# All eight one-hots of a pair of sum units on VectorE, and the pair's local numbers at the start of VectorE's step

## The chip, the cores and the metric

One Trainium2 chip, and the kernel runs on one of its cores. Time is device time in microseconds (us) of that core. The kernel before takes 5183.4 us, the median of three runs (5182.38 to 5206.27).

## What is computed

Two layers of message passing on a graph of 6250 nodes and 206250 edges, each node with 128 features, all in fp32. The change touches the first layer alone. With `src`, `dst` the ends of an edge (sorted by `dst`):

```python
h = x @ W_in2f
Wij = (ssp(edge_attr @ W_f1 + b_f1) @ W_f2 + b_f2) * edge_weight[:, None]   # ssp = softplus - log 2
x_ij = h[dst] * Wij                                                        # one message for each edge
agg = segment_sum(x_ij, src, num_segments=6250)                            # summed by the other end
x1 = layernorm(x + ssp(agg @ W_o1 + b_o1) @ W_o2 + b_o2)
```

The second layer is an attention over the same edges (a softmax over the edges of a node, a gather of `x1[src]`, a sum by `dst`), then norms.

## The kernel before, in words

The work is done in stages, one after the other: a prologue (tables, and the order of the edges by `src`), **messages**, **sum_messages**, the first layer's output, attention, the second layer's output.

**messages** makes the messages of all edges in the order of `dst` and scatters them to a DRAM array, where they lie in the order of `src`. It runs 427 steps of 4 tiles of 128 edges (53 bodies of a loop, each of 8 steps, which I call u0 to u7, and a rest). Each engine runs its own stream of instructions and they meet only at semaphores. In step i:

- TensorE (PE) makes the second filter layer of unit i-4 (`second_filter`, L1241 and L1244), transposes unit i-1 (L1213, L1216), makes the first filter layer and the gather of h by one-hots of unit i-2 (`first_filter`, L1225 and L1233). `ps_hdst`, which L1233 writes, is a single buffer: L1233 waits until ScalarE has copied the unit before out of it (L1346).
- ScalarE (ACT) runs the three parts of softplus of unit i-3 (L1335, L1340, L1352), the copy of `ps_hdst` (L1346), and the copies of the transposes of unit i-1 (L1327, L1329).
- VectorE (DVE) runs `rows_of` (L1087, L1088, even steps), `product` of unit i-4 (L1101, which waits for `second_filter` of the same step), `classify` (L1068 to L1075, in even steps, for two units), `softplus` of unit i-3 (L1094), which the next step's `second_filter` waits for.
- GpSimd (POOL) scatters the 4 tiles of a unit, with one indirect DMA each (L1381), as soon as `product` is done. It may lie up to 8 steps behind.
- SyncE (SP) issues the loads.

**The sums.** `segment_sum` takes the scattered messages in units of 512 rows (4 chunks of 128). Two units are a pair. For a pair, SP loads the rows (`load_pair`, L864), DVE subtracts the unit's first node from the node numbers that are carried in the last column (`locate_pair`, L873, the local numbers), eight one-hots of 128x128 are made of these, PE multiplies them with the messages (`total_pair`, L917, 8 fp32 products, which the trace lists as 16), and DVE adds the two results to `sums` (`add_pair`, L895). Of the eight one-hots, DVE makes six (`classify_pair`, L883, a comparison with a row of numbers), and ACT makes the last of each unit in two instructions (`classify_last`: L904 Square of the difference, L907 Relu of one minus it).

Sums of messages that are already scattered are made inside **messages**: the six steps u0, u1, u2, u4, u5, u6 of a body (`HOST`) each host one pair, in bodies 14 to 23 and 28 to 52 (`SUM_BODIES`), 210 pairs in all (tiles named `_early`). In a hosted step DVE runs, behind `softplus`, `add_pair` of the pair two before, `locate_pair` and `classify_pair` of this pair; ACT runs `classify_last` of this pair at the end of its step; PE runs `total_pair` of the pair one before at the end of its step. In bodies 14 to 26 the same loop also ranks edges, with two more DVE instructions in each even step (L1110, L1115).

The 96 pairs that are left are made in the stage **sum_messages** (tiles named `_late`), where DVE runs `locate_pair`, `classify_pair`, `add_pair` pair by pair, with nothing else on any engine but `classify_last`, `total_pair` and the loads.

The order in `pair_step` is written by hand; a stage with lag 0 acts on this step's pair, with lag 2 on the pair two before.

Of the kernel before, what the change touches and what calls it, by code (L numbers as in the profile page):

```python
# [6 lines left out]
ACT = mybir.ActivationFunctionType  # L7
AX = mybir.AxisListType

P = 128  # L10
# [10 lines left out]
STEP = 4  # L21
# [711 lines left out]
def wait(eng, sem, value):  # L733

    if not isinstance(value, int) or value > 0:
        eng.wait_ge(sem, value)
# [101 lines left out]
class Sums:  # L838


    def __init__(self, nc, ctx, t, where, ring):
        def sb(name, shape, dt=F32):
            return ctx.enter_context(nc.sbuf_tensor(f"{name}_{where}", shape, dt))

        def sem(name):
            return ctx.enter_context(nc.semaphore(f"{name}_{where}"))

        self.ring = ring
        self.msg = [sb(f"msg_in{r}", [P, 2, STEP, MSG]) for r in range(ring)]
        self.local, self.member = [sb(f"local_src{r}", [P, 2, STEP]) for r in range(ring)], [sb(f"member_src{r}", [P, 2, STEP, P]) for r in range(2)]  # L850
        self.apart = [sb(f"apart{r}", [P, P]) for r in range(2)]
        self.ps = [ctx.enter_context(nc.psum_tensor(f"ps_sum{r}_{where}", [P, 4 * P], F32)) for r in range(2)]
        self.loaded = [sem(f"msg_loaded{r}") for r in range(ring)]
        self.local_ok, self.member_ok, self.apart_ok, self.member_act_ok, self.made, self.added = (sem(x) for x in (
            "local_src_ok", "member_src_ok", "apart_ok", "member_act_ok", "sum_made", "sum_added"))
        self.at = [None] * 4


# [9 lines left out]
def locate_pair(nc, dve, t, z, k, x, unit0):  # L868

    dve.wait_ge(z.loaded[x % z.ring], 32 * (PAIRS // z.ring) * k + 32 * (x // z.ring + 1))  # L870
    wait(dve, z.made, PAIRS * k + (x + 1 - z.ring))
    wait(dve, z.member_act_ok, 2 * PAIRS * k + 2 * (x + 1 - z.ring))
    nc.vector.tensor_tensor(z.local[x % z.ring][:, :, :], z.msg[x % z.ring][:, :, :, D],  # L873
                            t.first_src[:, bass.ds(UNITS * k + (2 * x + unit0), 2)][:, :, None].to_broadcast([P, 2, STEP]), ALU.subtract).then_inc(z.local_ok, 1)


def classify_pair(nc, dve, t, z, k, x):

    dve.wait_ge(z.local_ok, PAIRS * k + (x + 1))
    wait(dve, z.made, PAIRS * k + (x - 1))  # L880
    for d in range(2):
        for c in range(STEP - 1):
            last = nc.vector.tensor_scalar(z.member[x % 2][:, d, c, :], t.ids16[:, :], z.local[x % z.ring][:, d, c:c + 1], None, ALU.is_equal)  # L883
    last.then_inc(z.member_ok, 1)

# [9 lines left out]
        nc.vector.tensor_tensor(t.sums[:, bass.ds(at, D)], t.sums[:, bass.ds(at, D)], z.ps[x % 2][:, d * P:d * P + D], ALU.add).then_inc(z.added, 1)  # L895


def classify_last(nc, act, t, z, k, x):

    act.wait_ge(z.local_ok, PAIRS * k + (x + 1))  # L900
    wait(act, z.made, PAIRS * k + (x - 1))
    wait(act, z.member_act_ok, 2 * PAIRS * k + 2 * x)
    for d in range(2):
        nc.scalar.activation(z.apart[d][:, :], t.ids[:, :], ACT.Square, bias=z.local[x % z.ring][:, d, STEP - 1:STEP], scale=-1.0).then_inc(z.apart_ok, 1)  # L904
    for d in range(2):
        act.wait_ge(z.apart_ok, 2 * PAIRS * k + (2 * x + d + 1))
        nc.scalar.activation(z.member[x % 2][:, d, STEP - 1, :], z.apart[d][:, :], ACT.Relu, bias=1.0, scale=-1.0).then_inc(z.member_act_ok, 1)  # L907


def total_pair(nc, pe, z, k, x):  # L910

    pe.wait_ge(z.member_ok, PAIRS * k + (x + 1))
    pe.wait_ge(z.member_act_ok, 2 * PAIRS * k + (2 * x + 2))
    wait(pe, z.added, 2 * PAIRS * k + (2 * x - 2))
    for d in range(2):
        for c in range(STEP):
            last = nc.tensor.matmul(z.ps[x % 2][:, d * P:d * P + D], z.member[x % 2][:, d, c, :], z.msg[x % z.ring][:, d, c, 0:D], start=(c == 0), stop=(c == STEP - 1))  # L917
    last.then_inc(z.made, 1)


def messages(nc, t):

    with ExitStack() as ctx:
# [131 lines left out]
        def _(dve):  # L1055
# [60 lines left out]

            def iteration(m, u, m0):
                j = m * BODY
                ranking = [(q, (m - first) * n + u // (BODY // n), u // (BODY // n)) for q, first, n in rank_round(m0) if u % (BODY // n) == 0]
                for q, b, x in ranking:  # L1120
                    rank_copy(q, b, x)
                step(j, u, N, [(LAG, rows_of), (LAG, product), (0, classify)])
                for q, b, x in ranking:
                    rank_mask(q, b, x)
                step(j, u, N, [(LAG - 1, softplus)])
                segment = sum_round(m0)
                if segment is not None and u in HOST:
                    shift, first, end = segment
                    pair_step(m - shift, HOST[u], end, (2, lambda k, x: add_pair(nc, dve, t, z, k, x, 0)), (0, lambda k, x: locate_pair(nc, dve, t, z, k, x, 0)),
                              (0, lambda k, x: classify_pair(nc, dve, t, z, k, x)), first=first)  # L1130

            def ranked(q):
# [185 lines left out]
        @block.scalar  # L1318
        def _(act):
            s = nc.scalar  # L1320
            act.preload_act_table_set(EXP_LN)

            def copies(j, u):
                i, b = j + u, u % 2
                act.wait_ge(memberT_made, i + 1)
                wait(act, pre_made, i - 1)
                s.copy(filtT[b][:, :], ps_filtT).then_inc(filtT_ok, 1)  # L1327
                wait(act, hdst_made, i - 1)
                s.copy(memberT[b][:, :, :], ps_memberT).then_inc(memberT_ok, 1)  # L1329

            def magnitude(j, u):
                i, b = j + u, u % 2
                act.wait_ge(pre_made, i + 1)
                wait(act, soft_ok, i - 1)
                s.activation(mag[b][:, :], ps_pre[b][:, :, :].rearrange("p k e -> p (k e)"), ACT.Abs).then_inc(mag_ok, 1)  # L1335

            def exponential(j, u):
                i, b = j + u, u % 2
                act.wait_ge(mag_ok, i + 1)
                s.activation(grown[b][:, :], mag[b][:, :], ACT.Exp, scale=-1.0).then_inc(grown_ok, 1)  # L1340

            def copy_hdst(j, u):
                i, b = j + u, u % 2
                act.wait_ge(hdst_made, i + 1)
                wait(act, msg_ok, i - 1)
                s.copy(hdst[b][:, :, :], ps_hdst[:, :, :]).then_inc(hdst_ok, 1)  # L1346

            def logarithm(j, u):
                i, b = j + u, u % 2
                act.wait_ge(grown_ok, i + 1)  # L1350
                wait(act, filter_made, i - 1)
                s.activation(soft[b][:, :], grown[b][:, :], ACT.Ln, bias=1.0).then_inc(soft_ok, 1)  # L1352

            def sign(q, b, u):
                n = PHASE_COLS[q]
                wait(act, counted[q], b - 1)
                if isinstance(b, int) and b < 2 and q > 2:
                    act.wait_ge(counted[q - 1], 55)
                s.activation(signs[u % 2][:, 0:n], phase_cols(t.hi, q), ACT.Sign, bias=t.thresholds[:, bass.ds(b, 1)]).then_inc(sign_ok[q], 1)

            def iteration(m, u, m0):
                step(m * BODY, u, N, [(3, magnitude), (3, exponential), (3, logarithm), (3, copy_hdst), (1, copies)])
                for q, first in count_round(m0):
                    sign(q, (m - first) * BODY + u, u)
                segment = sum_round(m0)
                if segment is not None and u in HOST:
                    shift, first, end = segment
                    pair_step(m - shift, HOST[u], end, (0, lambda k, x: classify_last(nc, act, t, z, k, x)), first=first)

            bodies(act, (7, 8, 14, 15, 24, 28, 29), {}, iteration)  # L1370
            for i in range(BODIES * BODY, N + LAG):
                step(i // BODY * BODY, i % BODY, N, [(3, magnitude), (3, exponential), (3, logarithm), (3, copy_hdst), (1, copies)])
# [15 lines left out]
def sum_messages(nc, t, x_in):  # L1388

    with ExitStack() as ctx:  # L1390
# [23 lines left out]
        def _(dve):  # L1414
# [13 lines left out]
                    pair_step(k, x, N, (0, locate), (0, classify), (2, add))  # L1428
            for x in range(2):
                pair_step(ROUNDS, x, N, (2, add))  # L1430

        @block.scalar
        def _(act):
            def classify(k, x):
                classify_last(nc, act, t, z, k, x)

            for x in range(PAIRS):
                pair_step(0, x, N, (0, classify))
            with act.Fori(1, ROUNDS) as k:
                for x in range(PAIRS):  # L1440
                    pair_step(k, x, N, (0, classify))

        @block.tensor
        def _(pe):
# [614 lines left out]
```

## Time and profile before

| | |
|---|---|
| median of 3 runs | 5183.4 us |
| the profiled execution | 5183.07 us, of which its span is 5181.4 us |
| PE busy | 4025.1 us (78%) |
| DVE busy | 3402.4 us (66%) |
| POOL busy | 3344.5 us (65%) |
| ACT busy | 2396.8 us (46%) |
| L904 ACT (Square for the last one-hot, early pairs) | 145.8 us busy, 514.9 us idle before it, 488.0 us of that until L873 |
| L1101 DVE (product) | 480.1 us busy, 487.4 us idle before it, 483.2 us of that until PE's L1244 |
| L1381 POOL (scatter), 1708 times | 1664.0 us busy, 784.1 us idle before it |

How to read it: "idle before" is time in which the engine stood still ahead of those instructions, and the name behind it is what ended the wait. The stage **messages** ends at about 2554 us of the span (the last scatter), **sum_messages** runs from about 2559 to 2790 us, attention fills most of the rest. Hosted sums first run at 676.6 us (the first L873) and stop for bodies 24 to 27.

### The profile page before, as it was taken

The numbers are of one execution on the slowest core, as the hardware profiler recorded it, in microseconds if no ns is written. First come the engines' busy times: TensorE is split into PE (matmuls) and PEld (weight loads), VectorE is DVE, ScalarE is ACT, GpSimd is POOL, SyncE is SP. The second block draws the span as 40 slices with busy tenths as digits, with TensorE's granted clock in tenths as the row PEclk, the third lists the DMA queues.
The fourth block names the chain that finished last, engine by engine and source line by source line (L and its number), as shares of the span: only waits on it lengthen the run. The fifth ranks groups of instructions, "written<-read, shape, count | busy, mean of one in ns | idle before, by whom it ended". The sixth has DMA issues, their size and how long they took to land. (4 is left out here: it accounts for less than half of the span.)

```text
span 5181.4 us, 126182 instructions
## 1 busy us (share of the span) xinstructions
PE 4025.1 (78%) x31104; PEld 3552.1 (69%) x31105; DVE 3402.4 (66%) x14150; ACT 2396.8 (46%) x5836; POOL 3344.5 (65%) x3494
## 2 busy tenths in 40 slices
PE   5988888888688888888699777777777777777762
PEld 3766777777687778778587666666666666666662
DVE  4777777777566666666586666665666566666657
ACT  5766756667566666666444322222222222222221
POOL 2677776667666666666400477777777777777771
PEclk8999999999899999999899788888888888888875
DMA  7223244443444444444473222222222222222252
GB/s 210 60 61 72 63 127 119 117 105 70 116 119 118 118 122 118 119 116 122 130 236 111 60 54 54 54 54 54 54 54 54 54 54 54 54 54 54 54 47 33
DMA packets 715185, 453.00 MB, mean 87 GB/s; under 512 B 546215, under 2 KB 579146, under 8 KB 714781
## 3 DMA queue, kind: packets, MB, share of 16 engines
q1 hardware_dynamic: 605404, 210.14, 18.9%
q0 software_dynamic: 109664, 241.51, 17.1%
q8 instruction: 48, 0.79, 0.1%
q14 instruction: 69, 0.56, 0.0%
HBM read 326.90 MB, written 140.88 MB: 90 GB/s over the span
## 5 line engine op out<-in xcount | busy, mean ns | idle before, releaser
L1381 POOL DMA_INDIRECT messages<-msg,place x1708 | 1664.0, 974 | 784.1 <-issue 513.4
L1671 POOL DMA_INDIRECT xg<-x_nodes,source x1708 | 1627.5, 953 | 530.3 <-issue 517.1
L1762 PE MATMUL ps_l<-xg,ewT 128*128 128x129 f32 x3416 | 599.7, 328 | 585.3 <-DMA xg<-x_nodes,source 555.8
L1762 PEld LDWEIGHTS ps_l<-xg,ewT 128*128 128x128 f32 x3416 | 502.3, 225 | 686.6 <-issue 686.5
L1804 ACT COPY ewT<-ps_ewT 128x512 f32<-128x512 f32 x427 | 250.3, 586 | 1543.6 <-PE ps_ewT L1752 1539.5
L1101 DVE SCALAR_TENSOR_TENSOR msg<-ps_filter,meta_ring,hdst 128x128 f32<-128x128 f32 x1708 | 480.1, 344 | 487.4 <-PE ps_filter L1244 483.2
L1743 PE MATMUL ps_w<-ident,meta_l 128*128 128x128 f32 x3416 | 754.4, 349 | 8.8 <-DVE other L1699 8.8
L1743 PEld LDWEIGHTS ps_w<-ident,meta_l 128*128 128x128 f32 x3416 | 666.9, 242 | 47.9 <-DVE other L1699 9.2
L1244 PE MATMUL ps_filter<-weights,soft 128*128 128x128 f32 x3416 | 527.9, 301 | 110.8 <-DVE soft L1094 110.8
L1244 PEld LDWEIGHTS ps_filter<-weights,soft 128*128 128x128 f32 x3416 | 442.8, 202 | 218.8 <-DVE soft L1094 133.9
L1706 DVE TENSOR_REDUCE top<-ps_w 128x2 f32<-128x512 f32 x427 | 294.5, 690 | 415.6 <-PE ps_w L1744 410.6
L1723 DVE SCALAR_TENSOR_TENSOR sums<-sums,shrink,ps_l 128x129 f32 x854 | 298.3, 349 | 345.4 <-PE ps_l L1762 252.7
L1233 PE MATMUL ps_hdst<-h,memberT 128*128 x5124 | 397.6, 225 | 160.1 <-issue 160.1
L1225 PE MATMUL ps_pre<-filtT,w 128*128 128x128 f32 x3416 | 500.8, 292 | 0.1
L1233 PEld LDWEIGHTS ps_hdst<-h,memberT 128*128 128x128 bf16 x5124 | 338.8, 101 | 201.4 <-issue 182.7
L1225 PEld LDWEIGHTS ps_pre<-filtT,w 128*128 128x128 f32 x3416 | 441.2, 202 | 0.2
L917 PE MATMUL ps_sum_early<-msg_in_early,member_src_early 128*128 128x128 f32 x3360 | 427.0, 280 | 0.0
L1744 PE MATMUL ps_w<-minus_big,other 128*128 128x128 bf16 x1708 | 420.4, 246 | 0.0
L917 PEld LDWEIGHTS ps_sum_early<-msg_in_early,member_src_early 128*128 128x128 f32 x3360 | 401.6, 194 | 9.9 <-DVE sums L895 0.5
L904 ACT ACTIVATE apart_early<-ids,local_src_early 128x128 f32<-128x128 f32 x420 | 145.8, 394 | 514.9 <-DVE local_src_early L873 488.0
L1797 ACT ACTIVATE ew<-ps_w,new_max 128x256 f32<-128x256 f32 x854 | 361.1, 479 | 0.1
L1752 PE MATMUL ps_ewT<-ident,ew 128*128 128x128 f32 x1708 | 348.2, 342 | 0.0
(324 smaller groups left out, 6774.8 us busy)
## 6 DMA issues: line engine op xcount, KB each, us to landing
msg_in_early<-messages SPq DMA_DIRECT2D x420, 258.0 KB
msg_in_late<-messages SPq DMA_DIRECT2D x192, 258.0 KB, 2.9
messages<-msg,place POOLq DMA_INDIRECT x1708
xg<-x_nodes,source POOLq DMA_INDIRECT x1708
f_ones<-filters_by_dst SPq DMA_DIRECT2D x854, 20.0 KB
meta_ring<-meta_by_dst SPq DMA_DIRECT2D x854, 4.0 KB
meta_l<-meta_by_dst SPq DMA_DIRECT2D x854, 4.0 KB
filters_by_dst<-in_edge_attr POOLq DMA_DIRECT2D x1, 4640.0 KB, 54.6
```

Of the source, the lines that this page charges most:

```text
L917: last = nc.tensor.matmul(z.ps[x % 2][:, d * P:d * P + D], z.member[x % 2][:, d, c, :], z.msg[x % z.ring][:, d, c, 0:D], start=(c == 0), s ...
L1101: last = v.scalar_tensor_tensor(msg[:, u, k, 0:D], ps_filter[:, k, :], meta[:, u, k, 0:1], hdst[b][:, k, :], ALU.mult, ALU.mult)
L1225: last = nc.tensor.matmul(ps_pre[b][:, k, :], t.w1[:, k, :], filtT[b][:, :], start=True, stop=True)
L1233: last = nc.tensor.matmul(ps_hdst[:, k, :], memberT[b][:, k, :], table[:, bass.ds(blocks[u][k // K] + part * D, D)], start=(part == 0), st ...
L1244: last = nc.tensor.matmul(ps_filter[:, k, :], act1[b][:, k * P:(k + 1) * P], t.weights[:, 1, :], start=False, stop=True, skip_group_check= ...
L1381: pool.indirect_dma_start(t.messages, bass.IndirectOffsetOnAxis(ap=place[:, u, k:k + 1], axis=0), msg[:, u, k, :], None).then_inc(scattere ...
L1671: pool.indirect_dma_start(xg[u][:, k, 0:D], None, t.x1_dram, bass.IndirectOffsetOnAxis(ap=source[u][:, k:k + 1], axis=0)).then_inc(gathere ...
L1743: nc.tensor.matmul(to, meta[u][:, k, 0:1].to_broadcast([P, P]), t.ident[:, :], start=True, stop=False, skip_group_check=True)
L1744: last = nc.tensor.matmul(to, other[b][:, k, :], t.minus_big[:, :], start=False, stop=True, skip_group_check=True)
L1752: last = nc.tensor.transpose(ps_ewT[b][:, k * P:(k + 1) * P], grown[b][:, k * P:(k + 1) * P], t.ident[:, :])
L1762: last = nc.tensor.matmul(ps_sum[b][:, at:at + MSG], share[b][:, k, :], xg[u][:, k, :], start=(k % K == 0), stop=(k % K == K - 1))
L1797: s.activation(grown[b][:, cols], ps_w[b][:, cols], ACT.Exp, bias=new[u][:, w:w + 1])
```

## The change

ACT's `classify_last` and its semaphores go away, in both stages; DVE's `classify_pair` makes all eight one-hots, so `member_ok` alone tells PE that the pair is ready. In **messages**, `locate_pair` runs at the start of DVE's hosted step, ahead of `rows_of` and `product`, instead of between `add_pair` and `classify_pair`. In **sum_messages** DVE's order stays.

```diff
@@ locate_pair
     wait(dve, z.made, PAIRS * k + (x + 1 - z.ring))
-    wait(dve, z.member_act_ok, 2 * PAIRS * k + 2 * (x + 1 - z.ring))
@@ classify_pair
     for d in range(2):
-        for c in range(STEP - 1):
+        for c in range(STEP):
             last = nc.vector.tensor_scalar(z.member[x % 2][:, d, c, :], t.ids16[:, :], z.local[x % z.ring][:, d, c:c + 1], None, ALU.is_equal)
@@ total_pair
     pe.wait_ge(z.member_ok, PAIRS * k + (x + 1))
-    pe.wait_ge(z.member_act_ok, 2 * PAIRS * k + (2 * x + 2))
@@ messages, VectorE's iteration
                 j = m * BODY
+                segment = sum_round(m0)
+                if segment is not None and u in HOST:
+                    shift, first, end = segment
+                    pair_step(m - shift, HOST[u], end, (0, lambda k, x: locate_pair(nc, dve, t, z, k, x, 0)), first=first)
...
                 step(j, u, N, [(LAG - 1, softplus)])
-                segment = sum_round(m0)
                 if segment is not None and u in HOST:
-                    shift, first, end = segment
-                    pair_step(m - shift, HOST[u], end, (2, lambda k, x: add_pair(nc, dve, t, z, k, x, 0)), (0, lambda k, x: locate_pair(nc, dve, t, z, k, x, 0)),
+                    pair_step(m - shift, HOST[u], end, (2, lambda k, x: add_pair(nc, dve, t, z, k, x, 0)),
                               (0, lambda k, x: classify_pair(nc, dve, t, z, k, x)), first=first)
@@ messages, ScalarE's iteration
-                segment = sum_round(m0)
-                if segment is not None and u in HOST:
-                    shift, first, end = segment
-                    pair_step(m - shift, HOST[u], end, (0, lambda k, x: classify_last(nc, act, t, z, k, x)), first=first)
```

The function `classify_last`, the tiles `apart` and ScalarE's block in `sum_messages` are deleted.

How the order moves. VectorE in the loop of bodies 29 to 52 of **messages**, before, from the end of step u1 to the product of u2 (L895 is the sum, L883 the one-hots, L1101 the product, L1094 softplus):

```order
L895 TENSOR_TENSOR sums<-sums,ps_sum_early 128x128
L736 REGISTER_ALU
L873 ISA
L873 TENSOR_TENSOR local_src_early<-msg_in_early,first_src 128x8
L879 REGISTER_ALU
L883 TENSOR_SCALAR member_src_early<-ids,local_src_early 128x128 x6
L1087 TENSOR_TENSOR place<-outside,meta_ring 128x8
L1088 COPY msg<-meta_ring 128x8
L1101 SCALAR_TENSOR_TENSOR msg<-ps_filter,meta_ring,hdst 128x128 x4
```

The same place after the change:

```order
L892 TENSOR_TENSOR sums<-sums,ps_sum_early 128x128
L876 REGISTER_ALU
L880 TENSOR_SCALAR member_src_early<-ids,local_src_early 128x128 x8
L870 ISA
L870 TENSOR_TENSOR local_src_early<-msg_in_early,first_src 128x8
L1071 TENSOR_TENSOR place<-outside,meta_ring 128x8
L1072 COPY msg<-meta_ring 128x8
L1085 SCALAR_TENSOR_TENSOR msg<-ps_filter,meta_ring,hdst 128x128 x4
```

The one-hots are eight instead of six, and the local numbers with their wait for the load (the row `L870 ISA`) now stand behind them and belong to the next pair, ahead of the next product.

ScalarE in the same loop, before, from the one-hots of one step to the copy of the next:

```order
L904 ACTIVATE apart_early<-ids,local_src_early 128x128 x2
L906 REGISTER_ALU
L907 ACTIVATE member_src_early<-apart_early 128x128
L906 REGISTER_ALU
L907 ACTIVATE member_src_early<-apart_early 128x128
L1335 ACTIVATE mag<-ps_pre 128x512
L1340 ACTIVATE mag<-mag 128x512
L1352 ACTIVATE soft<-mag 128x512
L1346 COPY hdst<-ps_hdst 128x512
```

and after:

```order
L1315 COPY memberT<-ps_T 128x512
L1321 ACTIVATE mag<-ps_pre 128x512
L1326 ACTIVATE mag<-mag 128x512
L1338 ACTIVATE soft<-mag 128x512
L1332 COPY hdst<-ps_hdst 128x512
```

L1335 to L1346 (after: L1321 to L1332) follow straight on the step before, with no instruction between that waits for VectorE's local numbers.

## Rows read from the trace of the kernel before

**Rows 1.** Busy time by stretch: length, engines, granted TensorE clock, DMA share, GB/s

```profile
core 0: us, PE busy (x) PEld busy (x) DVE busy (x) ACT busy (x) POOL busy (x), PEclk, DMA share, GB/s
300.00:650.00 350.00, 286.70 (x2570) 236.43 (x2567) 256.34 (x951) 246.03 (x486) 266.12 (x276) 0.95 0.31 66
650.00:800.00 150.00, 125.88 (x1077) 110.95 (x1076) 110.00 (x457) 86.91 (x207) 114.15 (x117) 0.93 0.49 126
800.00:1150.00 350.00, 303.20 (x2720) 267.79 (x2721) 260.47 (x1086) 215.36 (x521) 225.04 (x231) 0.98 0.46 116
1350.00:2500.00 1150.00, 1008.64 (x8858) 902.49 (x8858) 788.48 (x3421) 721.31 (x1738) 753.03 (x772) 0.95 0.47 119
2590.00:2790.00 200.00, 181.96 (x1433) 167.19 (x1432) 169.38 (x796) 96.14 (x352) 0.00 (x0) 1.00 0.74 225
3000.00:4000.00 1000.00, 733.46 (x4770) 667.14 (x4769) 605.58 (x2584) 282.57 (x796) 757.61 (x796) 0.82 0.24 54
```

**Rows 2.** Who waited for whom, 1400 to 2400 us: total, times, longest

```profile
ACT apart_early L904 <- DVE local_src_early L873: 262.0, 106, 3.4
DVE msg L1101 <- PE ps_filter L1244: 240.3, 100, 4.5
```

**Rows 3.** Timeline, steps u4 to u6 of one body: start, length, engine, line

```profile
1918.28 1.13 DVE L1101 SCALAR_TENSOR_TENSOR msg<-ps_filter,meta_ring,hdst 128x128 f32<-128x128 f32 x4 [3.84 <-PE ps_filter L1244]
...
1920.90 0.69 DVE L1094 SCALAR_TENSOR_TENSOR soft<-ps_pre,soft 128x512 f32<-128x512 f32 x1
...
1922.24 0.17 DVE L873 TENSOR_TENSOR local_src_early<-msg_in_early,first_src 128x8 f32<-128x8 f32 x1
1922.44 0.69 ACT L904 ACTIVATE apart_early<-ids,local_src_early 128x128 f32<-128x128 f32 x2 [2.77 <-DVE local_src_early L873]
1922.44 1.39 DVE L883 TENSOR_SCALAR member_src_early<-ids,local_src_early 128x128 f32<-128x128 bf16 x6
...
1923.42 0.97 SPq L864 DMA_DIRECT2D msg_in_early<-messages  x2
...
1923.98 1.13 DVE L1101 SCALAR_TENSOR_TENSOR msg<-ps_filter,meta_ring,hdst 128x128 f32<-128x128 f32 x4
...
1925.24 0.57 ACT L1346 COPY hdst<-ps_hdst 128x512 f32<-128x512 f32 x1
1925.37 0.69 DVE L1094 SCALAR_TENSOR_TENSOR soft<-ps_pre,soft 128x512 f32<-128x512 f32 x1 [0.27 <-ACT soft L1352]
...
1926.06 1.02 PE L1233 MATMUL ps_hdst<-h,memberT 128*128 x12 [0.84 <-issue]
...
1927.00 2.02 PE L917 MATMUL ps_sum_early<-msg_in_early,member_src_early 128*128 128x128 f32 x16
...
1928.17 0.15 DVE L1087 TENSOR_TENSOR place<-outside,meta_ring 128x8 int32<-128x8 f32 x1
...
1928.95 0.39 PE L1241 MATMUL ps_filter<-b_rows,ones 3*128 3x512 bf16 x1
...
1930.46 1.12 DVE L1101 SCALAR_TENSOR_TENSOR msg<-ps_filter,meta_ring,hdst 128x128 f32<-128x128 f32 x4 [2.06 <-PE ps_filter L1244]
```

**Rows 4.** DVE groups, 800 to 1150 us: busy, mean ns, idle before

```profile
L1110 DVE COPY_PREDICATED posT<-rank_mask,ps_rank_late 128x464 f32<-128x464 uint16 x29 | 19.4, 670 | 0.0
L1115 DVE TENSOR_SCALAR rank_mask<-hi,bucket_ids 128x464 bf16<-128x464 bf16 x29 | 11.4, 392 | 0.0
```

**Rows 5.** Timeline, one pair of the stage sum_messages

```profile
2656.60 0.17 DVE L873 TENSOR_TENSOR local_src_late<-msg_in_late,first_src 128x8 f32<-128x8 f32 x1
2656.62 2.05 PE L917 MATMUL ps_sum_late<-msg_in_late,member_src_late 128*128 128x128 f32 x16 [0.58 <-DVE sums L895]
...
2656.81 1.27 DVE L883 TENSOR_SCALAR member_src_late<-ids,local_src_late 128x128 f32<-128x128 bf16 x6
...
2658.73 0.17 DVE L873 TENSOR_TENSOR local_src_late<-msg_in_late,first_src 128x8 f32<-128x8 f32 x1
```

**Rows 6.** The late local numbers' tile: duration min/median/max ns, first and last start

```profile
L873 DVE TENSOR_TENSOR local_src_late<-msg_in_late,first_src x96: 159/168/170, 2562.9 to 2785.2; 128x8 f32<-128x8 f32 x96
```

**Rows 7.** DMA issues, late load of a unit: KB each, median us to landing

```profile
msg_in_late<-messages SPq DMA_DIRECT2D x192, 258.0 KB, 2.9
```

More of the change, by code:

```diff
@@ L850, in __init__ @@
         self.local, self.member = [sb(f"local_src{r}", [P, 2, STEP]) for r in range(ring)], [sb(f"member_src{r}", [P, 2, STEP, P]) for r in range(2)]
-        self.apart = [sb(f"apart{r}", [P, P]) for r in range(2)]
         self.ps = [ctx.enter_context(nc.psum_tensor(f"ps_sum{r}_{where}", [P, 4 * P], F32)) for r in range(2)]
         self.loaded = [sem(f"msg_loaded{r}") for r in range(ring)]
-        self.local_ok, self.member_ok, self.apart_ok, self.member_act_ok, self.made, self.added = (sem(x) for x in (
-            "local_src_ok", "member_src_ok", "apart_ok", "member_act_ok", "sum_made", "sum_added"))
+        self.local_ok, self.member_ok, self.made, self.added = (sem(x) for x in ("local_src_ok", "member_src_ok", "sum_made", "sum_added"))
         self.at = [None] * 4
@@ L895, in add_pair @@
         nc.vector.tensor_tensor(t.sums[:, bass.ds(at, D)], t.sums[:, bass.ds(at, D)], z.ps[x % 2][:, d * P:d * P + D], ALU.add).then_inc(z.added, 1)
[L898 to L907, printed above, removed]
 def total_pair(nc, pe, z, k, x):
     pe.wait_ge(z.member_ok, PAIRS * k + (x + 1))
-    pe.wait_ge(z.member_act_ok, 2 * PAIRS * k + (2 * x + 2))
     wait(pe, z.added, 2 * PAIRS * k + (2 * x - 2))
@@ L1430, in _ @@
                 pair_step(ROUNDS, x, N, (2, add))
[L1432 to L1441, printed above, removed]
         @block.tensor
```

## The prediction

> **What bounds the kernel now.** I read first the busy time by stretch, to find the pace of the steps that host sums [rows 1]. GpSimd's count of scatters is a clock for this: 4 are one step. Without sums, 276 scatters in 350 us are 1.268 us each, 5.07 us a step. With sums (the stretch to 2500 us) it is 1150 / 772 x 4 = 5.96 us a step, and where the loop ranks too (800 to 1150 us) 350 / 231 x 4 = 6.06. One scatter is busy 0.964 us without sums (266.12 / 276) and 0.975 with them (753.03 / 772), so GpSimd itself is no slower: it starves. 5.07 us is its floor, and it reaches it wherever messages are ready. TensorE is busy 88% of that stretch, but part of this is at 1.2 GHz (granted clock 0.95), and no engine is full.
>
> Second, the waits [rows 2]: ScalarE waits 262 us of 1000 for the local numbers, VectorE 240 us for the second filter. Two engines that wait for each other's late work are a loop, and the timeline shows it [rows 3]. Follow step u4 to u6: product 1918.28 (two units' `classify` behind it), softplus 1920.90, local numbers 1922.24, ScalarE's one-hots start at 1922.44 after 2.77 us of idling, and only behind them its three parts of softplus and the copy of `ps_hdst` (1925.24 to 1925.81), for which TensorE's L1233 has waited (1926.06), then the sums (1927.00), the next second filter (1928.95), and the product of u6 at 1930.46. The loop takes 12.18 us for two steps. When the step between hosts no sum it is about 2.0 us shorter (L917's 2.02), so a half body of four steps takes some 22.3 us, 5.6 a step, and the measured 5.96 is that plus what TensorE loses at 1.2 GHz behind its own waits. This loop, and not an engine's work, sets the pace.
>
> **The change, part by part.**
>
> *ScalarE loses L904 and L907 in 210 + 96 pairs.* That cuts the loop: nothing on ScalarE waits for VectorE's tail any more, so the copy of `ps_hdst` can run two microseconds and more earlier. Their own 1.0 us (1922.44 to the next instruction's start) is not worth a term by itself, as ScalarE idles anyway; the gain is the wait.
>
> *What is late next.* VectorE's own chain, which I add up for four steps from rows 3. (a) From softplus to the next step's product behind a hosted step: 1920.90 to 1923.98 is 3.08 us, and two one-hots more. A further one-hot costs less than its length, as they overlap: six take 1.39 us, and with a single one at about 0.28 (the late group of six, 1.27 us [rows 5], gives 0.20) that is 0.22 each, so 3.08 + 0.44 = 3.52. The local numbers move from one end of this stretch to the other and cost the same 0.2. (b) From product to softplus with `classify` (even steps): 1918.28 to 1920.90, 2.62, and 0.24 more for L1087 and L1088 where the product doesn't wait. (c) In odd steps: 1923.98 to 1925.37, less 0.27 of waiting, 1.12. (d) Behind a step that hosts nothing VectorE must wait for TensorE: softplus 0.69, a hop of 0.25 (as from L1346's end to L1233), and 1.51 from L1241 to the product, 2.45. Then u4: 2.45 + 2.62 = 5.07; u5: 3.52 + 1.12 = 4.64; u6: 3.52 + 0.24 + 2.62 = 6.38; u7: 4.64 less 0.2, as it has no local numbers, 4.44. The sum is 20.53 us, **5.13 a step**. u0 to u3 are the same.
>
> *The others' floors.* GpSimd 5.07. TensorE at full clock: second filter to second filter without waiting, from these rows, is 1.51 + L1233 and the first filter of about 1.7 + 2.0 of sums, near 5.2 hosted and 3.2 not, 4.7 a step. So VectorE and GpSimd are both at 5.1, and as TensorE keeps some idle time in front of u3 and u7, some dips to 1.2 GHz will stay. I take **5.2 us** in place of 5.96 for the 200 steps of bodies 28 to 52: 200 x 0.76 = **152 us less**. Bounds: 5.08 (176 less) and 5.5 (92 less).
>
> *Steps that rank too* (80, bodies 14 to 23): L1110 and L1115 add 0.67 + 0.39 = 1.06 us in each even step [rows 4], so 22.65 us for four, 5.66 a step against 6.06. That would be 80 x 0.40 = 32 us; but the first 150 us already run at 5.13 a step (117 scatters [rows 1]) on GpSimd's backlog and can't gain, so **25 us less** (0 to 35).
>
> *sum_messages.* Here the order is local numbers, one-hots, sums, with VectorE back to back: 2.13 us from one local to the next, as long as TensorE's 2.05 [rows 5], and 222.3 us for 95 intervals with its slower pairs and a wait for loads [rows 6]. Nothing covers two more one-hots: 96 x 2 x 0.20 = **38 us more**. If VectorE's few waits for TensorE absorb a part it is 27, at 0.28 each 54. The section on the DRAIN in the Trainium skill's page "VectorE: DVE Perf Modes" says the next operation doesn't start until the pipeline has emptied, which would charge each one-hot its whole length; by that the late term would be 54. The trace disagrees, six one-hots of 0.28 take 1.27 and not 1.7, and I go by the trace.
>
> *Local numbers first.* VectorE's wait for the pair's load now stands in front of `rows_of` and `product`, so what is queued behind it is the whole step, and GpSimd and TensorE behind that. The nearest case is in rows 3: the load for u6's pair is issued from 1923.42, the second unit about 1923.9, and VectorE will be free for it at 1928.2. A late load lands in 2.9 us [rows 7], 1926.8 here. So it costs nothing, with 1.4 us to spare at u2 and u6, and more elsewhere.
>
> **Sum:** -152 - 25 + 38 = -139, and 5183.07 - 139 = 5044 us, against the profiled execution, which lies 0.3 us from the median. A measurement can tell 0.5% (26 us) from no change.
>
> **The rivals.**
>
> *GpSimd is slowed by VectorE.* Each step gains 1.5 one-hots on VectorE, and GpSimd, now at its floor, has no slack for them. If each blocks descriptor writing for its 0.21 us, the floor is 5.07 + 0.32 = 5.39 a step: 200 x 0.57 = 114 less, 25 less, 38 more, 5082 us. Against it: the scatter is busy 0.975 us where VectorE makes six one-hots of this kind in most steps, and 0.964 where it makes none. 7 in 100. The Trainium skill's page "SBUF — State Buffer", section "Who interferes with whom", states this as a rule: `tensor_scalar` in a two-port mode takes the port pair that it shares with GpSimd, and that one blocks fully. By that rule this rival holds; the 0.011 us between the two stretches bears it out little.
>
> *The late stage loses TensorE's clock.* It has 1.00 now with TensorE busy 182 of 200 us; it would idle 0.5 us in each pair of 2.6, and attention, with 733 busy of 1000, is granted 0.82 [rows 1]. If the late stage falls to that, a third of it runs at 1.2 GHz, where a pair takes TensorE 4.1 us instead of the 2.6 us of VectorE: 3.0 a pair, 72 us in place of 38, 5078 us. 10 in 100.
>
> *VectorE's chain is longer* than I add up: 5.6 a step (one-hots at their full length of 0.3, dips of the clock as before). 72 less, 5 less, 45 more, 5151 us. 9 in 100, half of them within 0.5%. For it: the chain of before, added up in the same way, gave 5.6 where 5.96 is measured.
>
> *The load holds up the whole step: slower.* If loads in **messages** land late by w in every hosted step, the gain shrinks by 210 w, as VectorE's chain has no slack. At w = 0.66 nothing is left, from 0.79 on it is slower by over 0.5%; at w = 0.9 it is 5233 us. For it: the landing time of these loads isn't in the trace, and they share the DMA engines with scatters. Against it: at u6 it takes a landing of 4.3 + 0.8 = 5.1 us, against 2.9 measured at a DMA share of 0.74, where **messages** has 0.47; and at the other steps the load is issued earlier, so that one landing time rarely costs w in all six. 6 in 100.
>
> *Another wait takes ScalarE's place and nothing moves in* **messages** by more than the late stage costs. The rows show none. 4 in 100, at no change. That the change doesn't do what it says is excluded by the order of instructions: ScalarE's four are gone, VectorE's six are eight, the local numbers lead.
>
> **The numbers.** The forecast has 64 in 100, with 5044 us. Faster by over 0.5%: 64 + 7 + 10 + 5 = 86; same 4 + 4 = 8; slower 6. The best case is 176 + 35 - 27 = 184 less, 4999; on the other side the range goes to 5135, which takes in both rivals near 5080 and leaves out the longest chain, the late loads and the no change.
>
> **What would show it.** A step of 5.1 to 5.3 us by the count of scatters between 1400 us and the end; ScalarE's wait for the local numbers gone; VectorE's wait for the second filter (240 us of 1000) down to under 100; a late pair of 2.5 to 2.7 us at clock 1.00; the scatter busy 0.97. Wrong if VectorE waits for `msg_in_early` loads ahead of the local numbers, if the scatter's busy time grows, or if the late stage shows a granted clock below 1.

## The result, and the profile after

| | before | after |
|---|---|---|
| median | 5190.3 us (4 runs) | 4997.3 us (4 runs, 4989.0 to 5007.4) |
| the profiled execution | 5183.07 us, span 5181.4 | 5004.26 us, span 5002.6 |
| ratio of the runs | | 0.9626, 95% interval 0.9597 to 0.9655 |

The kernel is 3.7% faster. The forecast was faster, 5044 us with a range from 4999; the time lies 2 us below that range, so the gain was under-estimated: 179 us between the two profiled executions, where the sum gave 139.

The busy time by stretch answers to [rows 1]. First the changed kernel (length, engines' busy time, granted clock, DMA share, GB/s):

```profile
300.00:650.00 350.00, 289.11 (x2562) 239.03 (x2569) 255.57 (x952) 246.71 (x486) 266.31 (x275) 0.94 0.31 66
650.00:800.00 150.00, 137.81 (x1277) 124.09 (x1276) 130.87 (x563) 87.75 (x171) 114.46 (x117) 0.97 0.53 137
800.00:1150.00 350.00, 329.76 (x3122) 297.61 (x3120) 299.64 (x1304) 216.09 (x420) 266.76 (x274) 0.99 0.49 122
1350.00:2300.00 950.00, 906.22 (x8664) 828.28 (x8663) 791.89 (x3603) 585.63 (x1137) 723.33 (x740) 0.99 0.54 138
2420.00:2600.00 180.00, 146.37 (x1146) 132.99 (x1144) 160.46 (x779) 0.00 (x0) 0.00 (x0) 1.00 0.64 196
```

By GpSimd's count, a hosted step after 1350 us now takes 950 / 740 x 4 = 5.14 us (5.96 before), and 350 / 274 x 4 = 5.11 between 800 and 1150 us (6.06; this stretch now holds some steps without sums at its end). Both are GpSimd's pace without sums, 5.07, within 0.07. TensorE's granted clock rose from 0.95 to 0.99.

The waits from 1300 to 2300 us, in the order total, times, longest, answer to [rows 2]:

```profile
ACT filtT L1313 <- PE ps_T L1202: 292.0, 163, 4.3
POOL messages L1363 <- issue: 229.4, 751, 0.7
...
DVE place L1071 <- DMA messages<-msg,place: 63.2, 27, 5.6
...
DVE local_src_early L870 <- DMA msg_in_early<-messages: 29.2, 34, 4.3
...
DVE msg L1085 <- PE ps_filter L1230: 21.3, 25, 2.2
```

Of the two waits of the old loop, 262 and 240 us of 1000, the first is gone and the second is 21. VectorE now waits 63 us for **scatters**: L1071 writes the place numbers of a unit 8 steps on, and may not while GpSimd's scatter of the old ones is under way. That is the sign of GpSimd as the bound: the others run ahead until the ring of 8 units is full. A wait for the pair's load stands in front of the step as forecast, 29 us in 34 places; since VectorE is ahead it costs nothing (the first experiment bears this out).

One step of the changed kernel's timeline (start, length), to be read beside [rows 3]:

```profile
1906.13 0.68 DVE L1078 SCALAR_TENSOR_TENSOR soft<-ps_pre,soft 128x512 f32<-128x512 f32 x1
...
1906.73 0.69 DVE L892 TENSOR_TENSOR sums<-sums,ps_sum_early 128x128 f32 x2
...
1907.34 1.69 DVE L880 TENSOR_SCALAR member_src_early<-ids,local_src_early 128x128 f32<-128x128 bf16 x8
...
1908.95 0.15 DVE L870 TENSOR_TENSOR local_src_early<-msg_in_early,first_src 128x8 f32<-128x8 f32 x1
1909.02 1.11 DVE L1085 SCALAR_TENSOR_TENSOR msg<-ps_filter,meta_ring,hdst 128x128 f32<-128x128 f32 x4
...
1910.05 0.68 DVE L1078 SCALAR_TENSOR_TENSOR soft<-ps_pre,soft 128x512 f32<-128x512 f32 x1
```

From softplus to the next product is 2.89 us in this step, with two one-hots more, where the forecast's (a) said 3.52 and [rows 3] show 3.08 with six. Over the 80 hosted odd steps from 1400 to 2200 us (u1 and u5, in which no `rows_of` stands between) the median is 2.85 (2.78 to 2.96).

**Where the time went**, by marks that both traces have (first and last start of the local numbers in the two hosted parts, last scatter, first and last late local numbers, first matmul of attention):

| stretch | before, us | after, us | difference | forecast |
|---|---|---|---|---|
| to the first hosted pair | 676.6 | 673.7 | -2.9 | 0 |
| 60 pairs with ranking | 472.4 | 393.7 | -78.7 | |
| no sums, to the next hosted pair | 177.0 | 199.5 | +22.5 | -25 with the line above |
| 150 pairs | 1182.0 | 995.2 | -186.8 | |
| to the last scatter | 44.5 | 74.2 | +29.7 | -152 with the line above |
| to the first late pair | 10.4 | 10.5 | +0.1 | 0 |
| late pairs, first to last | 222.3 | 248.4 | +26.1 | +38 |
| to attention's first matmul | 130.5 | 146.6 | +16.1 | 0 |
| the rest | 2265.7 | 2260.8 | -4.9 | 0 |

The two positive lines inside **messages** are backlog, scatters that GpSimd still has to do: the other engines finish a hosted part earlier, and GpSimd works off what it still has.

### The profile page after: what moved, and what is told of

It is laid out like the page before. It is cut to its first block and busy times, and to the rows that moved or that the text cites. A ratio compares the mean times of both kernels' runs of the same rounds, so it can differ in the third digit from the quotient of the medians.

```text
span 5002.6 us, 123862 instructions
## 1 busy us (share of the span) xinstructions
PE 3938.7 (79%) x31076; PEld 3500.1 (70%) x31105; DVE 3471.0 (69%) x14762; ACT 2109.1 (42%) x4612; POOL 3345.8 (67%) x3494
## 5 line engine op out<-in xcount | busy, mean ns | idle before, releaser
L1230 PE MATMUL ps_filter<-weights,soft 128*128 128x128 f32 x3416 | 507.7, 293 | 133.1 <-DVE soft L1078 128.9
L1230 PEld LDWEIGHTS ps_filter<-weights,soft 128*128 128x128 f32 x3416 | 424.7, 196 | 242.7 <-DVE soft L1078 187.4
L1211 PE MATMUL ps_pre<-filtT,w 128*128 128x128 f32 x3416 | 490.4, 289 | 0.0
L1313 ACT COPY filtT<-ps_T 128x128 f32<-128x128 f32 x427 | 113.2, 265 | 643.5 <-PE ps_T L1202 600.5
L1219 PE MATMUL ps_hdst<-h,memberT 128*128 x5124 | 362.7, 222 | 1.5 <-issue 1.5
L880 DVE TENSOR_SCALAR member_src_early<-ids,local_src_early 128x128 f32<-128x128 bf16 x1680 | 352.7, 297 | 0.0
```

Of the source, the lines that this page charges most:

```text
L1211: last = nc.tensor.matmul(ps_pre[b][:, k, :], t.w1[:, k, :], filtT[b][:, :], start=True, stop=True)
L1219: last = nc.tensor.matmul(ps_hdst[:, k, :], memberT[b][:, k, :], table[:, bass.ds(blocks[u][k // K] + part * D, D)], start=(part == 0), st ...
L1230: last = nc.tensor.matmul(ps_filter[:, k, :], act1[b][:, k * P:(k + 1) * P], t.weights[:, 1, :], start=False, stop=True, skip_group_check= ...
```

## The experiments

The theories. **A**: the loop through ScalarE's wait is what the change cut, GpSimd paces the changed **messages**, and VectorE's chain is well under it, shorter than forecast because the local numbers left it. **B**: VectorE's chain is 5.13 us a step as forecast and paces it together with GpSimd. **C**: ScalarE's instructions themselves, not their wait, were the cost. In the first experiment's expectation the letter B stands for something narrower: that the local numbers cost the same at either end of the step.

### All eight on VectorE, local numbers at the old place

```diff
-                if segment is not None and u in HOST:
-                    shift, first, end = segment
-                    pair_step(m - shift, HOST[u], end, (0, lambda k, x: locate_pair(nc, dve, t, z, k, x, 0)), first=first)
...
+                    pair_step(m - shift, HOST[u], end, (2, lambda k, x: add_pair(nc, dve, t, z, k, x, 0)), (0, lambda k, x: locate_pair(nc, dve, t, z, k, x, 0)),
```

> The change without its second part: all eight one-hots on VectorE, the local numbers still between add and one-hots. Theory A (GpSimd's 5.07 us a step paces the changed kernel, and VectorE's chain got shorter than forecast because the local numbers, made ahead, no longer stand in it as a dependent hop): VectorE's chain is 5.1 to 5.2 us a step here and 5.6 to 5.7 where the loop ranks, so the kernel is 30 to 60 us slower than the change, about 5045 us, with 5.2 us a step after 1400 us. Theory B (the local numbers cost the same at either end, as forecast): within 10 us of the change, about 4997 us.

Measured: 4991.2 us, ratio 0.9623 (0.9608 to 0.9638), the same as the change; last scatter at 2334.6 us (2336.3 in the change). So where the local numbers stand makes no difference to the time once ScalarE doesn't wait for them. A's 30 to 60 us did not come, and B's "within 10 us" did. This doesn't yet say which chain paces, as it also follows if GpSimd paces both kernels. One step of this kernel's timeline:

```profile
1904.29 0.68 DVE L1078 SCALAR_TENSOR_TENSOR soft<-ps_pre,soft 128x512 f32<-128x512 f32 x1
1904.89 0.69 DVE L892 TENSOR_TENSOR sums<-sums,ps_sum_early 128x128 f32 x2
1905.64 0.17 DVE L870 TENSOR_TENSOR local_src_early<-msg_in_early,first_src 128x8 f32<-128x8 f32 x1
1905.93 1.71 DVE L880 TENSOR_SCALAR member_src_early<-ids,local_src_early 128x128 f32<-128x128 bf16 x8
1907.57 1.11 DVE L1085 SCALAR_TENSOR_TENSOR msg<-ps_filter,meta_ring,hdst 128x128 f32<-128x128 f32 x4
1908.60 0.68 DVE L1078 SCALAR_TENSOR_TENSOR soft<-ps_pre,soft 128x512 f32<-128x512 f32 x1
```

Softplus to product is 3.28 us in this step, one of the longest: the median of the 80 hosted odd steps from 1400 to 2200 us is 3.08 (3.00 to 3.31), not 3.52, and product to softplus is 1.03, not 1.12. The local numbers ahead do save 0.23 us (2.85), where the forecast had nothing, but neither chain reaches GpSimd's pace (shown below), so it doesn't show in the time.

### Local numbers first, ScalarE keeps its share

```diff
 # the kernel before, and in VectorE's iteration, ahead of rows_of and product:
+                segment = sum_round(m0)
+                if segment is not None and u in HOST:
+                    shift, first, end = segment
+                    pair_step(m - shift, HOST[u], end, (0, lambda k, x: locate_pair(nc, dve, t, z, k, x, 0)), first=first)
...
-                    pair_step(m - shift, HOST[u], end, (2, lambda k, x: add_pair(nc, dve, t, z, k, x, 0)), (0, lambda k, x: locate_pair(nc, dve, t, z, k, x, 0)),
+                    pair_step(m - shift, HOST[u], end, (2, lambda k, x: add_pair(nc, dve, t, z, k, x, 0)),
```

> The second part alone: the local numbers first, but ScalarE still makes the last one-hot of each unit in both stages. Theory A (the loop was through ScalarE's WAIT for late local numbers, not its 1.2 us of work): the wait is gone, messages run at GpSimd's floor of 5.1 us a step, sum_messages stays as before (222 us from first to last local), so 20 to 40 us faster than the change, about 4970 us. Theory C (ScalarE's two pairs of instructions themselves are what costs, and must go): messages stay above 5.5 us a step and the time above 5080 us.

Measured: 4960.2 us, ratio 0.9574 (0.9560 to 0.9587); last scatter at 2331.5 us, late pairs 221.0 us from first to last. This is what A said, and it excludes C: either part of the change alone brings **messages** to its floor, and this part does it without a price in **sum_messages**. VectorE waits 56 us in 850 for the pair's loads here, more than twice the change's share (29 in 1000), and GpSimd's pace is still 850 / 665 x 4 = 5.11.

### The change in messages, ScalarE's share kept in sum_messages

```diff
-        for c in range(STEP):
+        for c in range(STEP - 1 if z.shared else STEP):   # z.shared: only the late Sums, with ScalarE's block
...
```

> As the change in messages (all eight on VectorE, local numbers first), but in sum_messages ScalarE makes the last one-hots as before. Theory A: messages as in the change, sum_messages back from 248 to 222 us, about 26 us faster than the change, 4970 us. If the first layer's output stage, 16 us longer at a lower granted clock in the changed kernel's profile, hangs on the late stage's state, it goes back too and the gain is 40 us; if that is chance, it shows in no fixed relation.

Measured: 4969.1 us, ratio 0.9583 (0.9570 to 0.9596); last scatter 2335.6 us, late pairs 222.0 us. By the medians that is 28 us under the change, and the late stage's own marks give 26 (248.4 to 222.0). The stage behind it took 130.5 us as before, 16 less than in the change's profile, so the two profiled executions lie 42 us apart. Whether those 16 us hang on the late stage is taken up at the end.

### Two and six redundant one-hots more

They write a tile that nobody reads; `z.extra` is 2 in the first kernel and 6 in the second, in **messages** only.

```diff
+    if z.extra:
+        wait(dve, z.member_ok, PAIRS * k + x)
+        for c in range(z.extra):
+            nc.vector.tensor_scalar(z.junk[:, c, :], t.ids16[:, :], z.local[x % z.ring][:, c % 2, c // 2:c // 2 + 1], None, ALU.is_equal)
```

> The change with two redundant one-hots more per hosted pair on VectorE (ten instead of eight, into a tile that nobody reads), messages only. Theory A (VectorE's chain is some 4.65 us a step, 5.15 with ranking, and GpSimd's 5.07 to 5.13 paces): 0 to 5 us from bodies 28 on, up to 20 us in the ranking bodies, 5 to 25 us in all, about 5012 us. Theory B (VectorE's chain of 5.13 paces): 0.32 us in each of 280 steps, 90 us slower, about 5085 us. By the rule of the shared port (the Trainium skill, SBUF page) the scatter's busy time would also grow from 0.979 us.

Measured: 5005.1 us, ratio 0.9647 (0.9632 to 0.9662), 8 us over the change; the last scatter 6 us later. That lies in A's 5 to 25 us, and B's 90 us are excluded.

> The change with six redundant one-hots more per hosted pair (fourteen), messages only. Four more than in e5, where VectorE's chain came out at about 5.1 us a step, so 5.1 + 4 x 0.20 x 0.75 = 5.7 us a step. Theory A (with eight one-hots the chain is 4.7 to 4.8, 0.3 under GpSimd): 5.7 us a step after 1400 us, and 120 to 180 us slower than the change, about 5145 us. Theory B (it is 5.13 with eight, as forecast): 6.0 us a step, 250 us slower.

Measured: 5099.6 us, ratio 0.9822 (0.9804 to 0.9840), 102 us over the change: below A's 120 to 180 and far below B's 250, so the chain is shorter than even A had it. A miss of A's number, therefore, in the direction away from B. The busy time from 1350 to 2200 us, first of the change:

```profile
1350.00:2200.00 850.00, 814.92 (x7826) 745.74 (x7825) 719.13 (x3277) 525.72 (x1022) 647.14 (x662) 1.00 0.55 141
```

With two more:

```profile
1350.00:2200.00 850.00, 803.40 (x7628) 735.66 (x7628) 743.69 (x3440) 512.56 (x997) 648.45 (x662) 0.98 0.55 139
```

With six more:

```profile
1350.00:2200.00 850.00, 767.30 (x7183) 701.00 (x7182) 785.78 (x3706) 484.73 (x938) 613.96 (x624) 0.98 0.51 131
```

The same 662 scatters with eight and ten one-hots, and only with fourteen does GpSimd starve (624, 5.45 us a step, VectorE busy 92%). There VectorE's chain, with its waits for TensorE, sets the pace. Less six one-hots of 0.20 in three quarters of the steps, 0.9 us, it is an estimated **4.55 us a step** with eight: half a microsecond under GpSimd, where the forecast had it at 5.13. That estimate takes each one-hot at its start-to-start time and all of the chain as VectorE's. The one-hots' price is borne out by the medians from softplus to product in hosted odd steps: 2.85 us with eight, 3.26 with ten, 4.05 with fourteen.

### One more instruction on GpSimd, on both kernels

```diff
                 pool.wait_ge(msg_ok, i + 1)
+                wait(pool, junk_ok, i)
                 pool.sem_inc(t.ticks, 1)
+                nc.gpsimd.memset(pool_junk[:, :], 0.0).then_inc(junk_ok, 1)
```

> The change with one more GpSimd instruction in each of the 427 steps of messages (a memset of 128x256 into a tile that nobody reads), of a length m that this trace will show (some 0.2 to 0.4 us with its start). Theory A (GpSimd paces all of messages in the changed kernel): the last scatter comes later by nearly 427 m. Theory B (another engine's chain of the same length paces): by less than 150 m, only the steps that host no sums.

> The same extra GpSimd instruction in the kernel before. Theory A: there GpSimd starves in the hosted steps (5.96 us a step against 5.07), so only the steps without sums and the first hosted ones, under 200 of 427, pay: at most half of what the changed kernel pays.

GpSimd's timeline in the changed kernel with the load:

```profile
1901.42 0.97 POOL L1366 DMA_INDIRECT messages<-msg,place  x1 [0.31 <-issue]
1902.38 0.33 POOL L1364 MEMSET pool_junk<- 128x256 f32 x1
1902.88 0.97 POOL L1366 DMA_INDIRECT messages<-msg,place  x1 [0.17 <-issue]
1904.16 0.97 POOL L1366 DMA_INDIRECT messages<-msg,place  x1 [0.30 <-issue]
```

Two scatters are 1.46 us apart around it and 1.27 to 1.28 else, so m is 0.19: part of the 0.33 lies where the issue gap was. 427 x 0.19 = 81 us. The last scatter of the changed kernel moved from 2336.3 to 2417.5, by 81.2 us, and its time to 5081.8 us (ratio 0.9803, 0.9783 to 0.9823). On the kernel before it moved from 2552.5 to 2586.5, by 34.0 us, and the time to 5224.2 (ratio 1.0068, 1.0052 to 1.0083). That GpSimd paces all of **messages** after the change, and under half of it before, is shown. It also settles a rival that the busy time suggests: TensorE is busy 815 of 850 us in the changed kernel and GpSimd 647, and still the load on GpSimd comes through whole.

### The late stage in another order

```diff
-                    pair_step(k, x, N, (0, locate), (0, classify), (2, add))
+                    pair_step(k, x, N, (0, locate), (2, add), (0, classify))
```

> Local numbers first with ScalarE's share kept in both stages (e2), and in sum_messages the adds of the pair two before between the local numbers and the one-hots, so that the hop from the local numbers to the one-hots lies behind the adds. If that hop of 0.2 us is on VectorE's late chain, a late pair falls from 2.13 us to TensorE's 2.05 and the late stage from 221 to 205 to 215 us: 6 to 16 us faster than e2's 4960 us. If the hop is covered anyhow: no difference.

Measured: 4959.6 us, ratio 0.9561 (0.9547 to 0.9574), the same as without it (4960.2, late pairs 221.0); late pairs 220.9 us. The gain of 6 to 16 us did not come. The adds, now earlier, wait for TensorE's product in every second pair (48 waits, 24.4 us from 2340 to 2570 us); without the reordering its local numbers wait for TensorE 14 times in the late stage, 7.3 us. What the hop from the local numbers to the one-hots could give, 0.2 us in each of 96 pairs, is about what these waits add.

The best kernels are those that keep ScalarE in the late stage's work (4960, 4960 and 4969 us), the local numbers first alone being the smallest edit: 4960 us, 4.3% under the kernel before and, by the ratios, 0.5% under the change.

## Why the prediction was right or wrong

**Right.** The mechanism: a loop of waits through VectorE's late local numbers and ScalarE, cut; the first of its waits is gone, the second fell from 240 us in 1000 to 21, and TensorE's granted clock rose from 0.95 to 0.99. GpSimd's floor of 5.07 us, the best case, is what was reached (5.14), and the load on GpSimd shows it. For bodies 28 to 52 with their tail the forecast was -152 and -157 was measured. That this came out so near owes something to luck: the 5.2 us were taken from a VectorE chain of 5.13 that isn't there, and GpSimd's floor happens to lie beside it.

The loads: VectorE does wait for them ahead of the local numbers, in 34 places, which the forecast named as a sign of being wrong, so the 1.4 us to spare weren't always there. But it waits while it is ahead of GpSimd, and the first experiment, whose local numbers stand at the end of the step, takes the same time; the loads cost nothing that the runs can tell.

The port that GpSimd shares, the first rival, did nearly nothing: from 1350 to 2200 us a scatter is busy 0.975 us before (556.59 / 571), 0.978 in the change, 0.980 with ten one-hots and 0.984 with fourteen (647.14 / 662, 648.45 / 662 and 613.96 / 624). By the rule of the Trainium skill's page "SBUF — State Buffer", section "Who interferes with whom", one of the two engines is fully blocked while the other holds the shared ports in a two-port mode. The trace agrees at most in the sign: six one-hots more in a hosted step add 0.006 us to a scatter, 0.025 us a step, and not their length. Whether these one-hots run in such a mode no run here shows.

**Wrong: VectorE's chain, step (a).** 3.08 us from softplus to the next product was read from one step as VectorE's own time, and the two one-hots were added to it. But that step was one of the longest: in the 52 hosted odd steps of before from 1400 to 2200 us that have no idle time marked, the stretch takes 2.64 to 3.11 us, with a median of 2.69. Part of the surplus was a wait, as a row shows that the forecast left out:

```profile
1922.78 1.16 PE L1244 MATMUL ps_filter<-weights,soft 128*128 128x128 f32 x8
```

It ends at 1923.94, and the product that needs it starts at 1923.98, 0.15 us behind the end of the one-hots (1922.44 + 1.39), where in the first experiment it starts 0.07 before their end. Some 0.2 us were a wait, too short to be marked in the row. By the medians the 3.52 of the forecast is 0.67 too long: 0.39 for the step that was picked (3.08 for 2.69), 0.05 for the two one-hots (0.39 from 2.69 to the first experiment's 3.08, for 0.44), and 0.23 for the local numbers, which the forecast let cost the same at either end (3.08 to 2.85). Together with (c), 1.03 instead of 1.12, the forecast's own sum comes to 4.6 us a step instead of 5.13, beside the 4.55 estimated from fourteen one-hots. The bound of 5.5 and the allowance for dips of the clock were not needed.

**Wrong: the ranking steps, and this is most of the miss, 31 of the 40 us.** With 5.66 us a step the forecast gave them 32 us, less 7 for the first 150 us, which run on GpSimd's backlog: 25. They brought 79, and 56 net of the 22.5 us of backlog that GpSimd still had to work off. The step that failed is the VectorE chain of 5.66: the 60 pairs took 393.7 us for 78 steps, 5.05 us a step, GpSimd's floor again. It has two errors: the same (a), and that L1110 and L1115 were added in full, 0.53 us a step. Where VectorE's chain paces, with fourteen one-hots, the ranking pairs took 451.7 us for 78 steps, 5.79, and the 150 others 1085.1 us for 198, 5.48, so ranking cost 0.31 us a step. Part of it is hidden where VectorE waits for TensorE. The rank copy of the changed kernel (L1094, before L1110) in one step:

```profile
903.03 1.16 PE L1230 MATMUL ps_filter<-weights,soft 128*128 128x128 f32 x8
...
903.46 0.68 DVE L1094 COPY_PREDICATED posT<-rank_mask,ps_rank_late 128x464 f32<-128x464 uint16 x1
...
904.22 1.13 DVE L1085 SCALAR_TENSOR_TENSOR msg<-ps_filter,meta_ring,hdst 128x128 f32<-128x128 f32 x4
```

The filter ends at 904.19 and the product starts at 904.22, so the copy, done at 904.14, delays nothing. The gain of these steps was capped at 35 us by that chain, and so the range was too short on this side. That the median missed it by only 2 us is luck too: in the change's profile, of 5004 us, the stage ahead of attention took 16 us more than before, which the forecast did not have, and without them it would lie at 4988.

**Mis-sized: sum_messages**, +26 for +38. The one-hots cost what they should, 0.20 each from start to start, and the 54 us of their whole length did not come. The section of the Trainium skill's page "VectorE: DVE Perf Modes" that the forecast drew on ("The DRAIN you can't avoid") goes on to say that a next operation that is not held starts earlier, and with that the trace agrees. The adds start 1.58 us after the one-hots in the changed kernel's late pairs, 0.40 later than the 1.18 of before. First before, the row between those of [rows 5]:

```profile
2657.99 0.70 DVE L895 TENSOR_TENSOR sums<-sums,ps_sum_late 128x128 f32 x2
```

Then the change:

```profile
2441.29 0.17 DVE L870 TENSOR_TENSOR local_src_late<-msg_in_late,first_src 128x8 f32<-128x8 f32 x1
...
2441.49 1.66 DVE L880 TENSOR_SCALAR member_src_late<-ids,local_src_late 128x128 f32<-128x128 bf16 x8
2443.07 0.71 DVE L892 TENSOR_TENSOR sums<-sums,ps_sum_late 128x128 f32 x2
2443.71 0.17 DVE L870 TENSOR_TENSOR local_src_late<-msg_in_late,first_src 128x8 f32<-128x8 f32 x1
```

But from the adds to the next local numbers it is 0.64 where it was 0.74, so such a pair takes 2.42 instead of 2.13 [rows 5]; over all 95 intervals, with the slower ones, it is 2.61 instead of 2.34. `locate_pair` lost one of its three waits with the change; that this is the 0.10 fits, but no run took it alone.

**The rival of the late stage's clock** did not come: the late stage kept 1.00, with TensorE busy 146 of 180 us.

## What to carry to other kernels

When a chain is added up from start times, take each stretch from many steps and not from one (3.08 us was read where the median was 2.69), and look at each of its ends for another engine's instruction that ends within a few hundredths of it: such a stretch can hold a wait that no row marks. When two engines wait for each other's late work, as here, moving one small instruction to the front of its step can be worth all that moving the work to the other engine is worth, and costs nothing elsewhere. And test who paces a stage by putting a small known load on that engine: 81 us for 427 x 0.19 is a clearer answer than any row of busy time.

## What the runs showed that I had not expected

The stage behind **sum_messages** (to attention's first matmul) takes 130 us in some profiles and 139 to 149 in others. It goes with TensorE's clock in it. The kernel before, and then the changed kernel, for 70 us from 7 us into the stage (length, TensorE busy, granted clock, DMA share, GB/s):

```profile
2792.00:2862.00 70.00, 68.39 (x256) 0.78 0.00 1
2602.00:2672.00 70.00, 67.77 (x216) 0.65 0.00 1
```

A granted clock between 0.5 and 1 is a mixture of the two levels, 1.2 and 2.4 GHz. In the five profiles with some 130 us it is 0.78 to 0.80 in these 70 us, in the five with 139 to 149 it is 0.62 to 0.71. Ahead of the stage TensorE had been busy 182 of 200 us in the kernel before and 146 of 180 in the change. The five profiles in which ScalarE shares the late one-hots have 130.5, 130.1, 130.5, 128.8 and 140.0 us, the five without 146.6, 139.4, 148.6, 147.7 and 129.9. That leans to one side, with an exception on each, so what sets the clock stays open. Differences of this kind, 9 to 18 us, are as large as the whole spread of the changed kernel's runs (4989 to 5007 us), and 16 us of them lie between the two profiled executions.
